# A recurrent cell's products on four tiles of 32 columns, and one wait fewer on VectorE

**Profile.** The page is one execution under the profiler, slowest core; times in us unless marked ns, Lnnn a source line. Parts: engine busy times, 40 slices in busy tenths (PEclk is TensorE's granted clock), DMA queues, the critical chain, the costliest instruction groups (busy, mean ns, idle before and its releaser), DMA issues.

```text
span 2145.8 us, 96665 instructions
## 1 busy us (share of the span) xinstructions
PE 1975.3 (92%) x43413; PEld 1322.2 (62%) x43546; DVE 1571.2 (73%) x2521; ACT 1035.1 (48%) x1797; POOL 1243.8 (58%) x1531
## 2 busy tenths in 40 slices
PE   3899999999999999999999999999999888898896
PEld 1466666666666666666666676666666654455453
DVE  3788889888878888888888888887888523434243
ACT  1556566565656565656656565655565421111110
POOL 2877777776767777767767777767788400000000
PEclk8999999999999999999999999999999979999998
DMA  3010011101101101111010100101010100000000
GB/s 106 12 43 33 33 62 43 53 23 42 61 34 45 41 33 52 45 50 43 23 62 33 63 33 33 62 33 49 36 43 23 43 11 1 1 6 1 6 6 6
DMA packets 22651, 76.49 MB, mean 36 GB/s; under 512 B 3680, under 2 KB 5216, under 8 KB 21984
## 3 DMA queue, kind: packets, MB, share of 16 engines
q1 hardware_dynamic: 22240, 70.30, 8.8%
HBM read 18.91 MB, written 1.05 MB: 9 GB/s over the span
## 4 chain that ended last, share of the span: by engine, by line
PE 82%; DVE 6%; issue 5%; ACT 2%; DVEq 0%; POOL 0%; POOLq 0%; ACTq 0%
PE big L453 24%; PE big L505 14%; PE big L462 8%; PE low L519 8%; PE big L735 7%; PE big L481 6%; PE low L559 6%; PE low L569 3%; ACT gates L908 2%; DVE sq L1161 2%; DVE kept_part L1158 2%; PE big L475 2%; PE low L528 1%; PE low L534 1%; DVE new_part L1159 1%
## 5 line engine op out<-in xcount | busy, mean ns | idle before, releaser
L453 PE MATMUL big<-wqkv_s,x 128*128 128x512 f32 x1152 | 565.4, 620 | 19.7 <-issue 10.2
L337 POOL TENSOR_TENSOR rot<-rot 128x1024 f32<-128x1024 f32 x192 | 453.2, 2360 | 62.8 <-DVE rot L1011 62.5
L359 POOL TENSOR_TENSOR rot<-rot,rn 128x1024 f32<-128x1024 f32 x192 | 365.3, 1903 | 11.5 <-POOL rn L353 0.2
L505 PEld LDWEIGHTS big<-v,probT 32*32 32x32 f32 x24576 | 263.8, 104 | 164.3 <-issue 124.4
L505 PE MATMUL big<-v,probT 32*32 32x64 f32 x24576 | 310.5, 226 | 42.9 <-issue 38.8
L453 PEld LDWEIGHTS big<-wqkv_s,x 128*128 128x128 f32 x1152 | 207.4, 194 | 207.0 <-issue 181.7
L794 ACT ACTIVATE sq<-big 128x1024 f32<-128x1024 f32 x192 | 196.6, 1024 | 164.0 <-PE big L453 164.0
L1010 DVE TENSOR_TENSOR rot<-big,tab 128x1024 f32<-128x1024 f32 x192 | 233.0, 1213 | 43.8 <-ACT sq L794 35.1
L1020 DVE TENSOR_REDUCE ss<-sq 128x16 f32<-128x1024 f32 x192 | 229.7, 1215 | 18.1 <-ACT sq L794 16.7
L1011 DVE TENSOR_TENSOR rot<-big,tab 128x1024 f32<-128x1024 f32 x192 | 232.9, 1213 | 0.0
L735 PEld LDWEIGHTS big<-sq,cellh 128*128 128x128 f32 x1020 | 134.0, 190 | 159.6 <-DVE sq L1161 159.6
(11 more groups left out here) (127 smaller groups left out, 2822.9 us busy)
## 6 DMA issues: line engine op xcount, KB each, us to landing
kT<-kT SPq DMA_DIRECT2D x48, 512.0 KB, 3.5
v<-v SPq DMA_DIRECT2D x48, 512.0 KB, 3.4
wqkv_s<-wk SPq DMA_DIRECT2D x6, 512.0 KB, 3.5
wqkv_s<-wq SPq DMA_DIRECT2D x6, 512.0 KB, 3.5
wqkv_s<-wv SPq DMA_DIRECT2D x6, 512.0 KB, 3.9
wo_s<-wo SPq DMA_DIRECT2D x6, 512.0 KB, 3.5
w_s<-w SPq DMA_DIRECT2D x6, 341.0 KB, 3.3
w_s<-w SPq DMA_DIRECT2D x6, 192.0 KB, 3.6
```

Of the source, the lines that this page charges most:

```text
L337: pool.tensor_tensor(rot[:, buf, :], rot[:, buf, :], rot2[:, buf, :], ALU.add).then_inc(s["add_" + name], 1)
L359: pool.tensor_tensor(kv_order(rot[:, buf, :]), kv_order(rot[:, buf, :]), rn[:, t, :].unsqueeze(2).broadcast_to([P, HEADS, DH]), ALU.mult). ...
L453: mm = pe.matmul(big[:, slot, 512 * half:512 * half + 512], x[:, g, 2 * c + w].rearrange("p b i -> p (b i)"), wqkv_s[:, INNER * k + 512 * ...
L505: mm = pe.matmul(big[32 * row:32 * row + 32, slot, 256 * b + 64 * q:256 * b + 64 * q + 64], probT[32 * b:32 * b + 32, w, h % 2, h // 2, ha ...
```

**Starting point.**

| | before |
|---|---|
| median of 3 runs | 2145.77 us |
| profiled execution, its own time | 2147.56 us |
| span of the profile | 2145.8 us |
| TensorE matmul busy, whole span | 1975.3 us (92%) |
| VectorE busy, whole span | 1571.2 us (73%) |
| ScalarE busy, whole span | 1035.1 us (48%) |
| stretch 1758 to 2130 us (the cell): TensorE, VectorE, ScalarE busy | 331.62, 132.96, 46.87 us of 372 |
| granted TensorE clock in that stretch | 1.00 |
| the recurrent products' line in the chain that ended last | 7% of the span |

**Reference program.**

```python
def step(h, xt):
    cell_inputs = jnp.concatenate([xt, h], axis=-1)
    m = cell_inputs @ weight + bias
    g_act = m[:, :units]
    c_act = m[:, units:]
    c = jnp.tanh(c_act)
    g = jax.nn.sigmoid(g_act + 1.0)
    h_new = g * h + (1.0 - g) * c
    return (h_new, h_new)
...
_, ys = lax.scan(step, h0, xs)
```

**Patch.** The two 128x128 products of a step become eight, each with 32 columns of the weights and writing 32 partitions of the result; the sums and their place in PSUM are the same. VectorE's first operation of a step no longer waits for the semaphore of its own last state; it waits for the gates.

```diff
+            def recurrent(at, weights, of):
+
+                for half in range(2):
+                    for rows in range(0, P, 32):
+                        mm = pe.matmul(big[rows:rows + 32, 0, at + B * half:at + B * half + B],
+                                       weights[:, D * half + rows:D * half + rows + 32], of, start=False, stop=True,
+                                       skip_group_check=True)
+                return mm
...
                 pe.wait_ge(h_ready, n + 1)
-                for half in range(2):
-                    mm = pe.matmul(big[:, 0, at + B * half:at + B * half + B], cellh[:, D * half:D * half + D],
-                                   hist[:, n - 1, :] if n > 0 else h0[:], start=False, stop=True,
-                                   skip_group_check=True)
-                mm.then_inc(cell_mm, 1)
+                recurrent(at, cellh, hist[:, n - 1, :] if n > 0 else h0[:]).then_inc(cell_mm, 1)
                 warmers = STEP_WARMERS
...
                 last = hist[:, n - 1, :] if n > 0 else h0[:]
-                dve.wait_ge(h_ready, n + 1)
+
                 dve.wait_ge(gate_ready, n + 2)
                 dve.scalar_tensor_tensor(kept, update, 1.0, last, ALU.add, ALU.mult).then_inc(parts_ready, 1)
```

**Outcome.** Change in run time: -4.0%.

The kernel after takes 2065.74 us (median of 4 runs, 2060.62 to 2066.92), the kernel before 2149.02 us (4 runs, the three told above among them). The ratio is 0.9601, 95% interval 0.9566 to 0.9635: about 83 us less.

What follows compares the result with a forecast made beforehand. The prediction took the cell's ring of 256 serial steps through TensorE, ScalarE and VectorE as the bound. From 2145.8 us it subtracted 15 for the wait and 51 for the products: about 2080 us, range 2048 to 2118.

Steps and rivals of the forecast that it cites:

- The ring: Cell, last sixth of the span: 256 serial steps of 1.43 us through TensorE, ScalarE and VectorE; anything saved counts 256 times.
- The wait: Handover from ScalarE's gates to VectorE's start: 0.10 us becomes 0.04 with one wait, saving 15 us over 256 steps.
- the sum: Whole kernel: 2145.8 - 15 - 51 = about 2080 us, with both savings counted for all 256 steps.
- The products: TensorE's recurrent products in each step: 0.62 us becomes 0.42 with 16 narrow loads, saving 0.20 us, 51 us in all.
- The rival: Recurrent weight loads: no overlap across column tiles, 86 ns each, step about 0.8 us longer, about 2345 us; chance of slower 0.08.
- The slack of the warm-ups: TensorE between steps: warm-ups end 0.16 us before the next products, lose only 0.06 us and stay hidden.

**Why the prediction was right, and which terms were off.**

**The main cause: the weights of the recurrent products are loaded side by side on four column tiles, which took 0.27 us off a step of 1.43.** The prediction was 2080 us with a range of 2048 to 2118; the kernel took 2065.74 us against 2149.02, a ratio of 0.9601 (0.9566 to 0.9635). Inside the cell, measured from its first gates to its last, 81.8 us went (368.0 to 286.2). With the tiles alone, the old wait put back, 64.0 of them went; with the wait alone 18.2.

**The ring bounds the cell: right.** The prediction held that 256 steps follow one another in a ring of TensorE, ScalarE and VectorE, and that whatever comes off the ring counts once a step. A plain step went from 1.43 to 1.10 us. 238 of the 255 intervals between gates are of that kind, and 238 x 0.34 us is 81 us, the cell's difference.

**The wait: right, a little small.** The prediction gave 0.06 us a step and 15 us for VectorE's dropped wait. Two waits ahead of VectorE's first operation put a queue instruction of its own between the gates' end and the operation, 256 times, on the path. In the Trainium skill, "Perfetto Trace Analysis", section "Identifying Dependency Chains", it says that an instruction which waits on multiple engines may have EventSemaphore instructions inserted ahead of it; the trace of before agrees, with a queue instruction of 21 ns on the wait's line. Dropping the wait alone shortened a step to 1.36 us and the cell by 18.2 us. That is 0.07 us a step, more than the 21 ns: the handover went from 0.10 to 0.03 us, so issue time around the instruction went with it. The lesson for the sum is that the wait for VectorE's own earlier state, long fulfilled when the gates come, was not free.

**The products: right in kind, under-sized.** The prediction took 0.42 us for the products on four tiles, 0.20 us and 51 us saved. It assumed loads 11 to 24 ns apart. The lower end is 1.12 us divided by the 105 narrow loads of a burst of the attention scores, on eight tiles of 64x32; the upper end allowed for half as much overlap with all 128 rows in use. Sixteen loads took 0.22 us in all; one lasts 111 ns, so the other fifteen follow within 0.11 us, some 7 ns each, under the band's lower end. The burst that was read had this spacing too: its 1.12 us hold the last load's own 0.10 and four gaps of 34 to 78 ns. Its first 33 loads took 0.30 us in the kernel before, which is (0.30 - 0.10) / 32, some 6 ns a load. From the first load to the gates 0.65 us became 0.38: 0.27 saved. The measured term is 64.0 us in the cell, 13 more than forecast; with 3 more from the wait this is the distance from 2080 to 2066, less some 3 us by which the median of the runs before lay higher.

**Why narrow tiles are faster: shown by width and order.** All variants load the same 512 columns of weights a step. One tile of 128 columns needs 0.65 us from load to gates, two of 64 need 0.45, four of 32 need 0.38. If the loads of different tiles took turns, the total would not fall; it does, and the single loads show why. With one tile a load starts about every 110 ns, with two tiles two start every 55 ns, with four tiles four every 28 ns. If only the number of instructions counted, eight loads would beat sixteen; the kernel with two tiles of 64 has a cell of 304.8 us, 18.6 longer. In the order of tile after tile, four loads in a row on each, the same sixteen loads need 0.43 us to the gates and the cell is 11.5 us longer: some overlap is lost, most stays. The Trainium skill, "TensorEngine Tiling (Array Packing)", "Key Properties", states that "Different tiles can execute LdWeights and Matmul in parallel"; these numbers agree. One load lasts 190 ns with 128 columns, 138 with 64, 111 with 32: its own time falls too, by about 0.8 ns a column, with a fixed part of some 85 ns that narrowing to 32 does not remove. Behind the last load nothing was gained: the gates follow its end by 0.13 us before and 0.16 after. How this rest splits into product, write and start of the gates was not tried.

**The rival, no overlap at all and 2345 us: wrong.** The strongest way to slower was that loads of 128 rows on different column tiles don't overlap. It asked for 86 ns a load, 1.37 us for sixteen; they took 0.22.

**The slack of the warm-ups: the step that failed, without a cost.** The prediction said that the warm-ups (products whose results nobody reads, up to three between two steps) follow the recurrent products, so that their 0.16 us of slack before the next step loses only the 0.06 of the wait. It shrank to 0.03 us. The first warm-up starts 0.11 us after the start of the last recurrent product in most steps of both kernels. The gates follow that start too, but by 0.29 us before and by 0.25 after, so they came 0.05 us closer to the warm-ups; the handover, shorter by 0.07 us, took the rest. The chain after the change reads as if the warm-ups were now the bound, with 48% of the stretch from 1752 us to the end. They aren't: with two warm-ups a step still lasts 1.10 us. The warm-ups end 0.02 us behind VectorE's state, which does release the loads, and the chain, which is followed backward, names what ended last.

**Where 256 steps were too many: 14 of them.** The sum took the gain for every step. Steps that carry a piece of the input's fp32 product with 256 columns (two matmuls in the trace) were bound by TensorE already, at 1.51 us, and stayed at 1.50. The timeline of such a step in the kernel after:

```profile
1843.97 1.11 PE L695 MATMUL big<-xf,cellx 128*128 128x256 f32 x2
...
1844.60 0.17 DVE L1166 SCALAR_TENSOR_TENSOR sq<-kept_part,new_part 128x8 f32<-128x8 f32 x1
...
1845.23 0.22 PEld L727 LDWEIGHTS big<-sq,cellh 128*32 128x32 f32 x16 [0.64 <-DVE sq L1166]
```

The state is ready at 1844.77, the next loads start at 1845.23: 0.46 us of TensorE's own work in between. 14 such steps without their 0.34 us are 5 us not gained. With a warm-up less these steps fell to 1.3 us. The other three of the 255 intervals hold a long VectorE operation of the output; they take 1.36 to 1.37 us, where the same intervals took 1.43 to 1.58.

**What to carry to other kernels.**

In a latency ring with small products, read the time from the first weight load to the consumer's start: wide weights for a few columns cost mostly their load, and splitting the output over column tiles loads them side by side, best in an order that visits each tile in turn. Look for queue instructions of a wait's line in the chain, and drop a wait that another wait implies. When the ring gets shorter, count the steps that other work on the same engine already bounds, and test by removal whether a filler that the chain names is a bound or a tie.

**What was not expected of the hardware.**

Loads of 128x32 weights on four tiles follow each other after 7 ns on average, as closely as the 64x32 loads on eight tiles do within their burst (7 ns in the median): twice the rows on half as many tiles did not slow them.

The change between narrow and wide tiles, twice a step, cost the ring nothing that shows. The narrow loads start 0.05 us after the state, as the wide ones did, and the first warm-up product starts 0.11 us after the start of the last recurrent one, as before. What went is an overlap of loads. Before the change, the warm-ups' first load started at 1952.19, while the recurrent loads ran until 1952.35; now it starts at 1937.58, 0.02 us after the narrow loads end.
